# A sandwich block of attention and experts: half as many key placements per group, and another order in the prologue

**Profile.** The page is one execution under the profiler, slowest core; times in us unless marked ns, Lnnn a source line. Parts: engine busy times, 40 slices in busy tenths (PEclk is TensorE's granted clock), DMA queues, the critical chain, the costliest instruction groups (busy, mean ns, idle before and its releaser), DMA issues.

```text
span 646.9 us, 12320 instructions
## 1 busy us (share of the span) xinstructions
PE 585.2 (90%) x3624; PEld 380.1 (59%) x3624; DVE 469.2 (73%) x941; ACT 363.6 (56%) x649; POOL 306.9 (47%) x449
## 2 busy tenths in 40 slices
PE   3588999999999999999999999868998889999993
PEld 2254556556556556556556556436876557787772
DVE  3776676976966877877877768894697977767764
ACT  3065776666666566666666666634556345555451
POOL 5724444544533633633643543543473435646563
PEclk9679999999989999999999989969999989999998
DMA  8321211220220220220310312000002011011001
GB/s 271 96 36 20 53 28 21 55 58 18 52 60 14 53 61 13 54 43 23 62 34 33 62 34 100 2 32 2 32 2 82 1 49 50 1 49 49 17 0 32
DMA packets 20716, 28.33 MB, mean 44 GB/s; under 512 B 4272, under 2 KB 9040, under 8 KB 20560
## 3 DMA queue, kind: packets, MB, share of 16 engines
q1 hardware_dynamic: 20688, 28.00, 17.8%
HBM read 9.11 MB, written 6.29 MB: 24 GB/s over the span
## 4 chain that ended last, share of the span: by engine, by line
PE 63%; DVE 15%; POOL 8%; issue 7%; ACT 5%; DMA 1%; SPq 0%; DVEq 0%; POOLq 0%; ACTq 0%
PE ps_b L472 11%; PE ps_o L488 10%; PE ps_a L439 9%; DVE negmax L953 4%; PE ps_a L399 4%; PE ps_a L400 4%; PE ps_a L401 4%; PE ps_a L442 4%; PE ps_m L498 2%; POOL km L1389 2%; DVE after L915 2%; PE ps_o L399 2%; POOL rstd L1266 2%; PE ps_o L400 2%; PE ps_o L401 2%
## 5 line engine op out<-in xcount | busy, mean ns | idle before, releaser
L760 ACT ACTIVATE pt<-ps_b 128x512 f32<-128x512 f32 (+1 forms) x352 | 190.9, 559 | 124.7 <-PE ps_b L472 120.5
L953 DVE TENSOR_REDUCE negmax<-ps_a 128x2 f32<-128x1024 f32 (+2 forms) x192 | 196.8, 1040 | 48.1 <-PE ps_a L442 46.0
L472 PE MATMUL ps_b<-qd,km 104*128 104x256 f32 (+3 forms) x512 | 167.5, 386 | 5.7 <-ACT pt L760 4.5
L1389 POOL TENSOR_TENSOR km<-pt,km 128x512 fp32r<-128x512 f32 x72 | 93.1, 1293 | 89.1 <-ACT km L851 88.1
L439 PE MATMUL ps_a<-km,qd 96*128 96x512 f32 (+1 forms) x352 | 116.2, 405 | 14.1 <-DMA km<-qk_split 7.3
L472 PEld LDWEIGHTS ps_b<-qd,km 104*128 104x128 f32 x512 | 84.7, 194 | 73.0 <-ACT pt L760 36.4
L1289 POOL TENSOR_SCALAR_AFFINE_SELECT pt<-pt 64x512 f32<-64x512 f32 x128 | 88.4, 691 | 75.8 <-ACT pt L760 55.5
L488 PE MATMUL ps_o<-pt,vaug 128*32 128x512 f32 (+3 forms) x1024 | 96.5, 451 | 2.6 <-POOL pt L1294 2.6
L844 ACT ACTIVATE pt<-ps_a,b13c 128x512 f32<-128x512 f32 x72 | 49.4, 688 | 62.9 <-PE ps_a L401 62.0
L439 PEld LDWEIGHTS ps_a<-km,qd 96*128 96x128 f32 x352 | 63.2, 199 | 20.7 <-DVE negmax L953 10.5
L1185 DVE SCALAR_TENSOR_TENSOR pt<-ps_a,b13c,pt 128x512 f32<-128x512 f32 x64 | 47.8, 747 | 37.1 <-PE ps_b L617 32.5
(11 more groups left out here) (142 smaller groups left out, 806.8 us busy)
## 6 DMA issues: line engine op xcount, KB each, us to landing
qd<-qk_split SPq DMA_DIRECT2D x32, 128.0 KB
km<-qk_split SPq DMA_DIRECT2D x128, 32.0 KB
qd<-qk_split SPq DMA_DIRECT2D x32, 64.0 KB
km<-qk_split SPq DMA_DIRECT2D x128, 16.0 KB
xfT_kept<-xfs_hi SPq DMA_DIRECT2D x8, 256.0 KB, 2.1
xfT_kept<-xfs_lo SPq DMA_DIRECT2D x8, 256.0 KB, 2.2
xfT_hi<-xfT_kept SPq DMA_DIRECT2D x8, 256.0 KB, 3.2
xfT_lo<-xfT_kept SPq DMA_DIRECT2D x8, 256.0 KB, 3.4
```

The lines of the kernel that those rows point to most:

```text
L472: last = nc.tensor.matmul(bank[:, i * width:i * width + width], km[0:ROWS_SHIFTED, g, j, P * k:P * k + P], qd[0:ROWS_SHIFTED, g, 0:width], ...
L760: nc.scalar.activation(pt[:, k, heads[0]:heads[0] + len(heads), T - width:T], src, ACT.Exp).then_inc(exps_done, 1)
L953: nc.vector.tensor_reduce(negmax[:, g % 2, t, heads[0]:heads[0] + len(heads)], src, AX.X, ALU.max, negate=True).then_inc(maxes_done, 1)
L1389: nc.gpsimd.tensor_tensor(h_lo[p % 3], hbuf[p % 3], h_hi[p % 3].bitcast(F32), ALU.subtract).then_inc(h_split, 1)
```

**Old kernel.**

| what | us |
|---|---|
| median of 3 runs (lowest, highest) | 651.19 (649.55, 655.57) |
| profiled execution: its own time | 648.89 |
| profiled execution: its span | 646.9 |
| TensorE busy | 585.2 (90%) |
| VectorE busy | 469.2 (73%) |
| ScalarE busy | 363.6 (56%) |
| GpSimd busy | 306.9 (47%) |
| mean granted clock of TensorE | 0.964 of full |

**Computes.**

```python
x = x + _layernorm(_L0_attn_ref(_layernorm(x, axis=-1), ...), axis=-1)
x = x + _layernorm(_L0_ffn_ref(_layernorm(x, axis=-1), ...), axis=-1)

# in _L0_attn_ref
q = (x @ Wq.T + bq).reshape(B, T, H, D)
k = (x @ Wk.T + bk).reshape(B, T, H, D)
v = (x @ Wv.T + bv).reshape(B, T, H, D)
scores = jnp.einsum('bqhd,bkhd->bhqk', q, k) * attn_scale[0]
mask = _chunk_mask(T, CHUNK)
scores = jnp.where(mask[None, None], -jnp.inf, scores)
attn = jax.nn.softmax(scores, axis=-1)
out = jnp.einsum('bhqk,bkhd->bqhd', attn, v).reshape(B, T, C)
return out @ Wo.T + bo
```

**Patch.** The split is stored with the high part twice: queries as high, low, high, and keys as high, high, low. One transfer then places a group's queries (two before) and one places a head's keys (two before), so a group takes 5 transfers instead of 10. ScalarE writes the two high copies with one instruction. In the prologue, the constants are loaded in two pieces and `x` in three; `w13` and the second piece of the constants are loaded after the first two groups are placed; ScalarE issues two of the first group's four key transfers; GpSimd clears `km` from the start and ScalarE writes the rows of ones; VectorE normalises batch 0 ahead of `wa_lo`; the high part of the transposed input is written ahead of its plain copy; and TensorE turns the first shift after two units of group 1 instead of three.

```diff
-GROUP_DMAS = 2 + 2 * HG
+GROUP_DMAS = 1 + HG
+PARTS = 3
+KEYS_FROM_ACT = (2, 3)
...
-        qk_split = sb("qk_split", [P, 2, 2, T], F32R)
+        qk_split = sb("qk_split", [P, 2, PARTS, T], F32R)
...
+        def key_rows(g, j):
+
+            own = slice(HG * D * g + D * j, HG * D * g + D * (j + 1))
+            rows_of = PARTS * D
+            return (km[rows_of * j:rows_of * (j + 1), g, j, :].bitcast(F32),
+                    qk_split[own, 1, :, :].bitcast(F32))
...
-            sp.dma_start(cst[:, :], const).then_inc(const_in, 16)
+            sp.dma_start(cst[:, 0:SEL], const[:, 0:SEL]).then_inc(ident_in, 16)
+            sp.dma_start(xall[:, NT:2 * NT, :], x_dram[:, NT:2 * NT, :]).then_inc(x_second, 16)
             sp.dma_start(row[:, :], rows).then_inc(const_in, 16)
...
-            sp.dma_start(xall[:, NT:, :], x_dram[:, NT:, :]).then_inc(x_rest, 16)
-
+            sp.dma_start(xall[:, 2 * NT:, :], x_dram[:, 2 * NT:, :]).then_inc(x_rest, 16)
             sp.dma_start(w2_raw, w2).then_inc(w_in, 16)
-            sp.dma_start(w13_raw, w13).then_inc(w_in, 16)
...
-                rows_of = HG * D
-                sp.dma_start(qd[0:2 * rows_of, g, :].bitcast(F32),
-                             qk_split[rows_of * g:rows_of * (g + 1), 0, :, :].bitcast(F32)).then_inc(kq_in[g], 16)
-                sp.dma_start(qd[2 * rows_of:ROWS, g, :].bitcast(F32),
-                             qk_split[rows_of * g:rows_of * (g + 1), 0, 0, :].bitcast(F32)).then_inc(kq_in[g], 16)
+                own_rows = slice(HG * D * g, HG * D * (g + 1))
+                sp.dma_start(qd[0:ROWS, g, :].bitcast(F32), qk_split[own_rows, 0, :, :].bitcast(F32)
+                             ).then_inc(kq_in[g], 16)
                 if isinstance(s, int) and s == 0:
                     sp.wait_ge(misc_evacuated, use_number(None, "k") + 1)
-                    sp.wait_ge(operands_cleared, g + 1)
+                    sp.wait_ge(km_zeroed, g + 1)
                 for j in range(HG):
-                    own = slice(rows_of * g + D * j, rows_of * g + D * (j + 1))
-                    sp.dma_start(km[2 * D * j:2 * D * (j + 1), g, j, :].bitcast(F32),
-                                 qk_split[own, 1, 0, :].bitcast(F32).unsqueeze(1).broadcast_to([D, 2, T])
-                                 ).then_inc(kq_in[g], 16)
-                    sp.dma_start(km[2 * rows_of + D * j:2 * rows_of + D * (j + 1), g, j, :].bitcast(F32),
-                                 qk_split[own, 1, 1, :].bitcast(F32)).then_inc(kq_in[g], 16)
-
-            for g in range(G):
-                place_group(0, g)
+                    if not (isinstance(s, int) and s == 0 and g == 0 and j in KEYS_FROM_ACT):
+                        sp.dma_start(*key_rows(g, j)).then_inc(kq_in[g], 16)
+
+            place_group(0, 0)
+            place_group(0, 1)
+            sp.dma_start(w13_raw, w13).then_inc(w_in, 16)
+            sp.dma_start(cst[:, SEL:NCONST], const[:, SEL:NCONST]).then_inc(w_in, 16)
+            place_group(0, 2)
+            place_group(0, 3)
...
-            pe.wait_ge(const_in, 80)
+            pe.wait_ge(ident_in, 16)
...
-            for u in range(NU // 2):
+            for u in range(NU // 2 - 1):
                 scores(0, 1, u)
             shift_rows(0, 0)
+            scores(0, 1, NU // 2 - 1)
+            pe.wait_ge(ones_rows, G)
...
-                nc.scalar.activation(qk_split[:, which, 0, :], bank_of(number), ACT.Identity, bias=bias
+                his = qk_split[:, 0, 0:PARTS:2, :] if which == 0 else qk_split[:, 1, 0:PARTS - 1, :]
+                nc.scalar.activation(his, bank_of(number).unsqueeze(1).broadcast_to([P, 2, T]), ACT.Identity, bias=bias
                                      ).then_inc(qk_hi_done, 1)
...
-            evacuate_xT(use_number(None, "xT"))
+            split_hi(use_number(None, "xT"), xnT_hi[:, :], 0.0, xT_hi)
+            act.wait_ge(misc_evacuated, use_number(None, "xT") + 1)
+            nc.scalar.activation(xnT, ps_m[:, :], ACT.Identity).then_inc(xT_whole, 1)
...
+            act.wait_ge(km_zeroed, 1)
+            for j in KEYS_FROM_ACT:
+                act.dma_start(*key_rows(0, j)).then_inc(kq_in[0], 16)
             read_v(0, use_number(None, "v"))
+            for g in range(G):
+                act.wait_ge(km_zeroed, g + 1)
+                nc.scalar.activation(km[ROWS:ROWS_SHIFTED, g, :, :],
+                                     cst[ROWS:ROWS_SHIFTED, ONES:ONES + HG].unsqueeze(2).broadcast_to(
+                                         [ROWS_SHIFTED - ROWS, HG, T]), ACT.Identity).then_inc(ones_rows, 1)
             place_shift(0, 0)
...
             norm_stats(0, 0, x_tile(0))
+            normalise(0, 0, x_tile(0), xn, xn_ready)
             dve.wait_ge(attn_weights, 1)
             nc.vector.tensor_tensor(wa_lo[:, :, :], wa[:, 0:2, :], wa_hi[:, :, :].bitcast(F32), ALU.subtract
                                     ).then_inc(attn_weights, 1)
-            normalise(0, 0, x_tile(0), xn, xn_ready)
-            split_xT_lo(0)
+            split_lo(xnT_lo[:, :], xnT_hi[:, :], xT_hi, 0)
...
-            dve.wait_ge(x_rest, 16)
+            dve.wait_ge(x_second, 16)
             norm_stats(0, 1, x_tile(1))
...
+            clear_operand(0)
+            clear_operand(1)
             pool.wait_ge(half_set, 1)
             inverse_deviation(0, 0)
-            pool.wait_ge(const_in, 80)
-
-            def clear_operand(g):
...
-                nc.gpsimd.memset(km[:, g, :, :].rearrange("p j t -> p (j t)").bitcast(F32), 0.0).then_inc(km_zeroed, 1)
-                pool.wait_ge(km_zeroed, g + 1)
-                nc.gpsimd.tensor_scalar(km[ROWS:ROWS_SHIFTED, g, :, :],
-                                        cst[ROWS:ROWS_SHIFTED, ONES:ONES + HG].unsqueeze(2).broadcast_to(
-                                            [ROWS_SHIFTED - ROWS, HG, T]), 1.0, 1.0, ALU.mult, ALU.mult
-                                        ).then_inc(operands_cleared, 1)
-                pool.wait_ge(operands_cleared, g + 1)
-
-            clear_operand(0)
-            clear_operand(1)
+            clear_operand(2)
+            clear_operand(3)
...
             inverse_deviation(0, 1)
-            for g in range(2, G):
-                clear_operand(g)
```

More of the change, by code:

```diff
@@ L97, in use_number @@
     return b * len(USES) + (after_first - len(USES) + USES.index(name))
-IDENT, MASK, SEL, TRI, REV = 0, P, 2 * P, 2 * P + (NP - 1) * P, 2 * P + (NP - 1) * P + EG * EG
+IDENT, MASK, TRI, REV = 0, P, 2 * P, 2 * P + EG * EG
 ONES = REV + E
-NCONST = ONES + HG
+SEL = ONES + HG
+NCONST = SEL + (NP - 1) * P
 def follower(b, g, stage):
@@ L237, in block_kernel @@
         ps_y = ps_o
-        x_first, x_rest = sem("x_first"), sem("x_rest")
+        x_first, x_second, x_rest = sem("x_first"), sem("x_second"), sem("x_rest")
+        ident_in = sem("ident_in")
         const_in, wattn_in, w_in = sem("const_in"), sem("wattn_in"), sem("w_in")
@@ L243, in block_kernel @@
         weights_hi, weights_lo = sem("weights_hi"), sem("weights_lo")
-        operands_cleared, ones_placed, half_set = sem("operands_cleared"), sem("ones_placed"), sem("half_set")
+        ones_rows, ones_placed, half_set = sem("ones_rows"), sem("ones_placed"), sem("half_set")
         scores_ready, maxes_done = sem("scores_ready"), sem("maxes_done")
@@ L585, in _ @@
             project_T(use_number(None, "k"), 1)
+            pe.wait_ge(xT_whole, 1)
             project_tokens(use_number(None, "v"), 2, xnT)
@@ L774, in split_experts @@
                 if part == 0:
-                    act.wait_ge(w_in, 32)
+                    act.wait_ge(w_in, 48)
+                    act.wait_ge(const_in, 64)
                     act.wait_ge(be_cleared, 2)
@@ L778, in split_experts @@
                         nc.scalar.activation(dst, src, ACT.Identity).then_inc(weights_hi, 1)
-                    nc.scalar.activation(sel[:, :], cst[:, SEL:TRI], ACT.Identity).then_inc(weights_hi, 1)
+                    nc.scalar.activation(sel[:, :], cst[:, SEL:NCONST], ACT.Identity).then_inc(weights_hi, 1)
                 dst, _, src = third(part)
@@ L822, in _ @@
             nc.scalar.activation(wa_hi[:, :, :], wa[:, 0:2, :], ACT.Identity).then_inc(attn_weights, 1)
-            act.wait_ge(const_in, 80)
+            act.wait_ge(ident_in, 16)
             nc.scalar.activation(ident_bf[:, :], cst[:, IDENT:IDENT + P], ACT.Identity).then_inc(small_hi, 1)
@@ L939, in split_qk_lo @@
                 bias = col[:, 5:6] if which == 0 else col[:, 1:2]
-                nc.vector.scalar_tensor_tensor(qk_split[:, which, 1, :], bank_of(number), bias,
+                lo = qk_split[:, which, 1 if which == 0 else PARTS - 1, :]
+                nc.vector.scalar_tensor_tensor(lo, bank_of(number), bias,
                                                qk_split[:, which, 0, :].bitcast(F32), ALU.add, ALU.subtract
@@ L1167, in _ @@
                 maxima(0, 1, u)
+            dve.wait_ge(x_rest, 16)
+            dve.wait_ge(const_in, 64)
```

(12 more changed lines are left out.)

**After the run.** Change in run time: +1.0%.

The changed kernel took 659.87 us as the median of 7 runs (651.25 to 660.61), the kernel before 649.55 us (646.40 to 655.57) in the 7 runs it is compared with. The recorded ratio is 1.0105, with a 95% interval of 1.0058 to 1.0152: about 1% slower. The two medians differ by more, 1.6%: five of the seven runs of the changed kernel took 657 to 661 us and two took 651 to 653, and the ratio of the means (657.46 and 650.71 us) is 1.0104. The profiled execution took 653.02 us with a span of 651.2 us, so it lies among the quicker runs of this kernel, and its trace shows only a part of the loss.

The account below looks back on a forecast made before the run. The prediction took TensorE to bound the steady stages, busy 51.62 of 53.00 us. From 651.2 us it took 6.3 gained before the loop and added 0.7 for longer reads: about 645.6 us, range 641.5 to 649.5.

Parts of the forecast that it names:

- The term for the longer reads: In the loop: each query or key read grows from 0.69 to about 1.1 us, mostly hidden; 14 times 0.05, 0.7 us lost.
- With the clearing moved ahead: Before the first scores: VectorE's normalisation of the second batch, 5.76 us beside GpSimd's clearing, should take little over one.
- Two placements on each of two queues need one step instead of seven: First group's key placements before the first scores: six issue steps of 0.74 us fewer, 4.4 us less.
- Together I put this at 0.7 us earlier: Before the first key issue: earlier transposes and no plain copy in the chain, against longer reads; net 0.7 us earlier.
- The turn of the shift after two units instead of three: Prologue: brings the first exponentials forward by about one unit's maxima, 1.2 us.
- Half as many transfers buy nothing in the loop: Steady stages: TensorE sets the time and no scores wait for a placement, so halving transfers gains nothing.
- The prologue's gain: Before the first exponentials: scores about 5.1 us earlier plus 1.2 us from the earlier shift, about 6.3 us gained.
- the longer reads reaching TensorE in full: In the loop: ScalarE's longer reads cost 14 x 0.45 = 6.3 us, cancelling the gain; time near 651.2 us.

**Why the prediction was wrong.**

The main cause of the loss is ScalarE's longer reads of queries and keys, which write the high part twice. With the second copy left out in the loop the changed kernel took 649.32 us instead of 659.87, a ratio to the kernel before of 0.9938 instead of 1.0105; with nothing but the longer reads added to the kernel before it took 658.12 us, ratio 1.0113. Halving the placements and reordering the prologue cost nothing that shows in the time, and did not bring what was forecast either.

- *The term for the longer reads was mis-sized: "most is hidden, and I charge 0.05 us each".* The length of one read was right (1.12 us measured, about 1.1 forecast, 0.69 before). But of the 0.86 us that a stage's two reads grew by, 0.66 reaches TensorE, 0.33 for each read: 0.38 us because VectorE's low part, which frees the bank for the next transposes, starts later, and 0.23 us ahead of the transposes of the shifts, whose bank the late exponentials hold, with small shifts between. A stage at full clock was 49.37 us and is 50.03; over seven stages that is an estimated 7 x 0.66 = 4.6 us, not 0.7. The prediction looked at the exponentials alone, and not at who frees the bank that the read reads.
- *TensorE's clock was not in the sum.* Between the kernels with longer reads and those without, the medians differ by 6 to 11 us, more than 4.6. In each of the profiles TensorE drops to half clock for short stretches in the loop; one such stretch made a stage 51.59 us long instead of 50.03. From the first to the last read of the queries the profiled execution took 295.47 us in the kernel before, with one such stretch, and 304.86 us with nothing but the longer reads added, with four. Of these 9.4 us about 3.9 are longer stages (298.0 instead of 294.2 us, added up from stages at full clock), and the other 5.5 go with the stretches. But the longer reads do not set their number: the changed kernel's profile has two in this part, and with the second copy left out it has three; and with the longer reads alone a further one (clock 0.51 from 46 to 53 us) came before the first longer read. Over all runs the mean of the recorded clocks was 0.953 to 0.955 in each of the four kernels with longer reads everywhere, and 0.959 to 0.965 in the kernel before and the two with one copy throughout the loop. That the longer reads make these stretches more frequent is likely by this and not shown, since the clock can't be set by itself; how much of the 6 to 11 us is the clock's stays open.
- *"With the clearing moved ahead" was right for the second batch and overlooked the first.* The second batch's normalisation fell from 5.76 to 1.23 us, as forecast. But the clearing of groups 2 and 3 now ran beside the first batch's normalisation, on the chain to the first transposes: 3.86 us instead of 1.11. With that clearing held back until the normalisation was done, the first scores came at 21.10 instead of 24.27 us and the median was 3.3 us lower (656.56 us; the intervals of the two ratios overlap). The Trainium skill, "SBUF — State Buffer", section "Who interferes with whom", says that a VectorE instruction in a two-port mode, which a `tensor_scalar` can enter, contends with GpSimd for a shared pair of ports, and that the one that issues first holds the pair for its whole instruction while the other is blocked. The trace agrees that VectorE was held up, and can't show by what: the first batch's four tile instructions took 1.72 to 1.91 us each while two clearings of 1.81 to 1.83 us ran, and the four took 1.11 us together without them.
- *"Two placements on each of two queues need one step instead of seven: 4.4 us less" failed.* From the first key issue to the first scores the step fell from 7.3 to 5.8 us, 1.5 us less. The two transfers on ScalarE's queue took 2.30 us to issue beside SyncE's 1.53, so the four were out after 2.3 us where SyncE alone needed 2.98: 0.7 us saved, not half. And with all four on SyncE the step was 5.1 us, so the second queue cost 0.6 us. A likely reason, not tested by itself, is the order: SyncE went on to the next group's queries at 20.07 us, just ahead of ScalarE's second transfer at 20.12. The Trainium skill, "DMA: Bandwidth & Descriptors", section "Issuing engines are not separate DMA queues", says that transfers of several issuing engines run on the same DMA engines and that issuing from several saves sequencer time only. The traces agree that only issue time was saved, 0.7 us, and here more than that was lost behind it: from the end of the last key issue to the first scores it took 3.5 us with two queues and 2.2 with one.
- *"Together I put this at 0.7 us earlier", of the chain before the first key issue, had the wrong sign.* That chain ended 2.3 us later (18.50 instead of 16.23 us): the first transposes came 2.65 us later (11.04 instead of 8.39), and the rest of the chain was only 0.4 us shorter.
- *The turn of the shift after two units instead of three was about right, though not tested by itself.* From the first scores to the first exponentials it was 14.4 us and became 13.5: 1.0 us gained, 1.2 forecast.
- *"Half as many transfers buy nothing in the loop" held.* With one copy and the halved transfers a stage at full clock is 49.39 us, with all the transfers of the kernel before 49.37.

The prologue's gain was thus 0.2 us at the first exponentials instead of 6.3, and the loop's cost an estimated 4.6 us and more instead of 0.7. The prediction did name the way in which the time ended on the other side, the longer reads reaching TensorE in full, and three quarters of them did (0.66 of 0.86 us); but it priced that case at 651.2 us, since it kept the prologue's gain, and gave slower by over 1% a chance of 0.05.

**What to carry to other kernels.**

When an instruction on a helper engine gets longer, follow every buffer that it holds to whoever waits for it, also through a second engine; here VectorE passed most of ScalarE's 0.43 us on to TensorE, which waited 0.38 us. When work is moved out of one chain, look at what it lies beside in its new place: the clearing left the second normalisation and landed on the first. And where TensorE sets the time, measure a change over many runs and count the half-clock stretches in each profile before two profiles are compared: here the profiles had from one to four of them between the same two reads of the loop.

**What was not expected of the hardware.**

- Two queues that issued at the same time got little done side by side: two key transfers took 2.30 us to issue on ScalarE's queue beside 1.53 on SyncE's, where SyncE alone issued four in 2.98 us, and the scores that wait for them started sooner after the first issue with SyncE alone (5.1 instead of 5.8 us).
- Kernels whose stages differ by 0.66 us in 49 differed by 6 to 11 us in the medians, with TensorE at half clock in some stretches (0.51 over 7 us). And 3 us won in the prologue were seen in the median of one pair of kernels (659.87 and 656.56 us) and not of another (649.32 and 649.03 us); neither pair is clear of the noise.
- The recorded clock can miss a stretch. With all four transfers on SyncE the first two score matmuls took 1.19 us together at 23.38 us, where the view by windows shows a clock of 1.00; in the changed kernel the same two took 1.19 us at a recorded 0.50, and such a pair in its loop took 0.62 us at 1.00.
